# Scaled identities made in four batches, and two small loads that trade queues, in a recurrent kernel on one core

## The diff under test

VectorE makes the identities for stages 1, 2, 3 and 4 as batches of 1, 2, 3 and 4, each raising the count `onto_ready` by one. The last batch, the copy into `hT` and the transpose into `hB` move into step 0, behind `next_q(0, 2)`. TensorE waits for count 3 ahead of stage 3's injection and for count 4 ahead of stage 4's, in the steps with `par` 1. The load of `bsrc` (8 KB) moves from SyncE's queue, ahead of `wih`, to ScalarE's; that of `gridn` (32 KB) from ScalarE's to SyncE's, between `wih` and `whh`.

```diff
@@ SyncE
-            sp.dma_start(bsrc[:, :], gate_b).then_inc(ld_bias, 16)
             sp.dma_start(wih[:, :, :, :], w_ih).then_inc(ld_ih, 16)
+            sp.dma_start(gridn[:, :], cond.rearrange("b (q f) -> (b q) f", f=64)).then_inc(ld_grid, 16)
             sp.dma_start(whh[:, :, :, :], w_hh).then_inc(ld_hh, 16)
@@ ScalarE
-            act.dma_start(gridn[:, :], cond.rearrange("b (q f) -> (b q) f", f=64)).then_inc(ld_grid, 16)
+            act.dma_start(bsrc[:, :], gate_b).then_inc(ld_bias, 16)
@@ TensorE, step
                 pe.wait_ge(q_kept, t * 4 + 1)
+                if par:
+                    pe.wait_ge(onto_ready, 3)
                 inject(3, 0, z[:, 2, :], True)
...
                 pe.wait_ge(q_kept, t * 4 + 2)
+                if par:
+                    pe.wait_ge(onto_ready, 4)
                 inject(4, 0, z[:, 3, :], True)
@@ VectorE, step
                 next_q(t, 2)
+                if t == 0:
+                    for n in range(6, 10):
+                        ins = scaled_identity(n)
+                    ins.then_inc(onto_ready, 1)
+                    nc.vector.tensor_copy(hT[:, :], condT[:, :]).then_inc(hT_ready, 2)
+                    nc.vector.transpose(hB[:, :], condT[:, :]).then_inc(h0_ready, 1)
@@ VectorE, ahead of the steps
             cubic(0, 1)
-            for n in range(1, len(ONTO)):
+            for n in range(1, 3):
                 ins = scaled_identity(n)
             ins.then_inc(onto_ready, 1)
-            nc.vector.tensor_copy(hT[:, :], condT[:, :]).then_inc(hT_ready, 2)
-            nc.vector.transpose(hB[:, :], condT[:, :]).then_inc(h0_ready, 1)
+            for n in range(3, 6):
+                ins = scaled_identity(n)
+            ins.then_inc(onto_ready, 1)
```

## What the kernel has to compute

```python
def rk4_step(q, p, drive):                      # layer 0, 32 times; dq_i, dp_i from
    dq = q - q**3 / 3 - p + drive + tanh(q) @ coupling.T + bias   # four stages
    dp = EPSILON * (q + ALPHA - BETA * p)
    ...
def cell(h, x):                                 # layer 1 (GRU), 32 times
    i_r, i_z, i_n = split(x @ W_ih + b_ih); h_r, h_z, h_n = split(h @ W_hh + b_hh)
    r, z = sigmoid(i_r + h_r), sigmoid(i_z + h_z)
    h = (1 - z) * tanh(i_n + r * h_n) + z * h
...
x = x + L0(cond, cond, x); x = x + L1(cond, x)
x = x + L2(x, cond)        # linear interpolation along the features at the grid
x = x + L3(x, cond)        # block attention with one query, layer norm
```

## The kernel as it stood

| what | value |
|---|---|
| median of 3 runs | 191.59 us (190.98 to 191.89) |
| the profiled execution's own time | 191.21 us |
| its span | 189.4 us |
| PE busy | 171.3 us (90%) |
| DVE busy | 146.7 us (77%) |
| ACT busy | 130.7 us (69%) |
| POOL busy | 130.2 us (69%) |
| chain that ended last | PE 64%; DVE 19%; issue 6%; ACT 3%; POOL 3%; DMA 3%; SPq 1% |
| DMA | 9.69 MB, mean 51 GB/s |

### Profiler output for the unedited kernel

How to read it: one execution, slowest core, us unless ns; L and a number is a source line. 1 busy time by engine, 2 the same in 40 slices (tenths; PEclk the granted TensorE clock), 3 DMA queues, 4 the chain that set the end, 5 groups by cost and what they waited for, 6 DMA issues and landing times.

```text
span 189.4 us, 18751 instructions
## 1 busy us (share of the span) xinstructions
PE 171.3 (90%) x8065; PEld 119.8 (63%) x8065; DVE 146.7 (77%) x791; ACT 130.7 (69%) x581; POOL 130.2 (69%) x342
## 2 busy tenths in 40 slices
PE   7755999999999999999999999999999989998820
PEld 6434776676667776677667676766667756655610
DVE  2743888888888888888888888888888875227995
ACT  5442778887788887888888788877878889433310
POOL 3532567878888888888888788877767771625483
PEclk9999999999999999999999999999999999999985
DMA  5901304130002000200200020006400000000014
GB/s 145 362 12 61 116 0 147 64 111 0 0 3 111 0 0 19 95 0 2 82 30 0 2 112 0 0 3 206 126 2 0 0 2 5 2 3 0 0 55 166
DMA packets 5080, 9.69 MB, mean 51 GB/s; under 512 B 1080, under 2 KB 3136, under 8 KB 5056
## 3 DMA queue, kind: packets, MB, share of 16 engines
q1 hardware_dynamic: 4048, 8.76, 13.4%
q10 hardware_dynamic: 1008, 0.68, 1.2%
HBM read 8.36 MB, written 1.08 MB: 50 GB/s over the span
## 4 chain that ended last, share of the span: by engine, by line
PE 64%; DVE 19%; issue 6%; ACT 3%; POOL 3%; DMA 3%; SPq 1%; DVEq 0%; POOLq 0%
PE p_x L508 21%; PE p_x L500 18%; PE p_gru L526 9%; PE p_gru L520 8%; DVE p_x L928 5%; PE p_x L621 3%; DMA wih<-in_w_ih_dram 3%; DVE q L936 2%; ACT t_full L378 2%; DVE p_x L912 2%; DVE base L915 2%; PE p_x L535 2%; PE p_gru L515 2%; DVE p_x L930 1%; PE p_gru L650 1%
## 5 line engine op out<-in xcount | busy, mean ns | idle before, releaser
L508 PEld LDWEIGHTS p_x<-t_full,coup 128*32 128x32 f32 x4096 | 46.4, 111 | 29.4 <-ACT t_full L378 28.2
L508 PE MATMUL p_x<-t_full,coup 128*32 128x32 f32 x4096 | 59.8, 198 | 2.1 <-issue 1.1
L378 ACT ACTIVATE t_full<-p_x 128x64 f32<-128x64 f32 x127 | 28.5, 224 | 28.5 <-DVE p_x L928 23.7
L500 PE MATMUL p_x<-z,onto 128*32 128x64 f32 x1024 | 42.4, 229 | 2.3 <-issue 1.3
L500 PE MATMUL p_x<-q,onto 128*32 128x64 f32 x1536 | 42.2, 219 | 0.0
L520 PE MATMUL p_gru<-wih,x 128*32 128x192 f32 x528 | 36.0, 329 | 2.7 <-issue 1.5
L526 PE MATMUL p_gru<-whh,hT 128*32 128x192 f32 x528 | 35.9, 333 | 0.3 <-DVE hT L978 0.3
L333 ACT ACTIVATE dist<-ixb,kon 128x256 f32<-128x256 f32 x64 | 31.9, 501 | 0.1
L500 PEld LDWEIGHTS p_x<-q,onto 128*32 128x32 f32 x1536 | 31.7, 110 | 0.0
L928 DVE SCALAR_TENSOR_TENSOR p_x<-p_x,g 128x64 f32<-128x64 f32 x96 | 21.5, 224 | 9.5 <-PE p_x L508 5.1
L500 PEld LDWEIGHTS p_x<-z,onto 128*32 128x32 f32 x1024 | 23.9, 108 | 7.2 <-issue 2.8
(11 more groups left out here) (111 smaller groups left out, 298.3 us busy)
## 6 DMA issues: line engine op xcount, KB each, us to landing
ixb<-grid_scratch SPq DMA_DIRECT2D x8, 512.0 KB, 3.7
wih<-in_w_ih_dram SPq DMA_DIRECT2D x1, 768.0 KB, 5.5
whh<-in_w_hh_dram SPq DMA_DIRECT2D x1, 768.0 KB, 7.0
out_dram<-drv SPq DMA_DIRECT2D x4, 128.0 KB, 1.7
out_dram<-drv ACTq DMA_DIRECT2D x4, 128.0 KB, 1.7
xT<-in_x_dram SPq DMA_DIRECT2D x1, 448.0 KB, 4.1
coup<-in_coup_t_dram SPq DMA_DIRECT2D x1, 256.0 KB, 3.3
xT<-in_x_dram SPq DMA_DIRECT2D x1, 256.0 KB, 3.0
```

The source lines that it names most:

```text
L378: nc.scalar.activation(t_full[:, :], src, ACT.Tanh).then_inc(t_ready, 1)
L500: nc.tensor.matmul(bank[s][32 * j:32 * j + 32, :], onto[:, ONTO.index((s, k)), 32 * j:32 * j + 32], source, start=first, stop=False, skip_ ...
L508: ins = nc.tensor.matmul(bank[s][32 * j:32 * j + 32, 32 * rnn:32 * rnn + 32], coup[:, rm, P * rnn + 32 * j:P * rnn + 32 * j + 32], t_full[ ...
```

## Measured

Change in run time: +0.51%.

| what | before | after |
|---|---|---|
| median of 8 runs | 191.92 us (190.98 to 192.43) | 192.75 us (192.27 to 193.38) |
| ratio, 95% interval | | 1.0051 (1.0034 to 1.0068) |
| the profiled execution's own time | 191.21 us | 193.38 us |
| its span | 189.4 us | 191.6 us |
| PE busy | 171.3 us (90%) | 173.0 us (90%) |

The kernel is 0.5% slower. The two traces lie 2.2 us apart in span and the medians only 0.83 us: the profiled run after is the longest of its eight, the one before one of its kernel's shorter. The traces therefore tell where time moves; how much it is worth, the ratios tell.

A forecast was written before the change was run, and what follows sets the result against it. The prediction took the load of wih, not the identities, to bound the first 12 us, where the change acts once. Wih landing 0.2 to 0.4 us earlier, with waits free, summed to -0.25 us: 191.3 us, range 190.3 to 192.2.

The forecast's parts named there:

- Earlier identities buy nothing: First 12 us: bringing stage 2's identities forward by 1.8 us only lengthens TensorE's wait for wih, which lands at 8.01 us.
- The last four identities and the two copies fall where VectorE has time: After stage 2 in the first pass: about 1.04 us of identities fall where VectorE waits for stage 3's coupling anyway.
- wih, issued 0.43 us earlier, lands 0.2 to 0.4 us earlier: At the start: bsrc's issue leaves the slot ahead of wih; 0.2 to 0.4 us of the 0.43 counts as landing time.
- The added waits have no price: Two waits in every second step, 32 executions, met at once after the first pair; 1.15 us in both neighbouring steps.
- The 1.50 us of "issue" may keep part of the gain: TensorE's stall at 9.63 us may keep part of the gain if what it waits for does not come earlier.
- The strongest way to a slower end: First pass: longer loop and new load order grow the 1.50 us stall by about 1 us; slower by over 0.5%: 0.13.

## Review

### Why the prediction was wrong

The forecast was 191.3 us, 0.25 us faster; measured were 192.75 us against 191.92 us. The main cause of the loss, as far as it was isolated: two parts of the change, either of which is enough, lengthen TensorE's first two steps. The two added waits alone measured 1.0039 (1.0018 to 1.0059), the two moved loads alone 1.0031 (1.0012 to 1.0050); the whole change 1.0051, less than their sum. From the end of the second step on, all eleven traces take 168.6 to 168.9 us.

In the traces the loss is not in TensorE's three stretches of "issue" in the first pass (3.86 us in sum before, 3.85 us after), but in wih's landing, 0.74 us later, and in what lies on the chain between that landing and the third stretch's end, TensorE's work for the most part. Without the stretches this took 6.88 us before and 8.13 us after, with a granted clock of 0.50 in part of it. It took 6.87 to 6.88 us in the four traces with the clock at 1.00 there (before, early identities, bsrc alone moved, gridn alone moved), and 7.91 to 9.46 us in the five with a stretch at 0.50: the whole change, the moved loads alone, the added waits alone (9.46 us), and the batches with their waits, traced twice. The kernels of these five measured 0.28% to 0.51% slower, the other three at most 0.20%. No run varied the clock by itself, so this is read from single traces and not shown by an experiment. The traced run after the change is also the longest of its eight, 2.2 us above the traced run before where the medians differ by 0.83 us, so its sizes are upper ends.

- *Earlier identities buy nothing, since TensorE then waits for wih.* Right. With the two identities of stage 2 counted early, the other seven left ahead of step 0 and one wait added, the ratio was 0.9998 (0.9981 to 1.0015).
- *The last four identities and the two copies fall where VectorE has time.* Right: the four ended at 10.64 us, while TensorE stood until 12.47 us. The rows it was read from show the identities alone; in the trace before, VectorE stood idle there for 2.11 us, until stage 3's coupling.
- *wih, issued 0.43 us earlier, lands 0.2 to 0.4 us earlier.* Wrong in sign. Issued at 2.10 instead of 2.54 us, it took 6.65 instead of 5.47 us and landed at 8.75 instead of 8.01 us. Nor did it land earlier with the loads alone (8.48) or with only bsrc moved (8.59).
- *The added waits have no price, since a neighbouring step with such waits takes the same 1.15 us.* This is the step that failed hardest. The steady steps indeed cost no more (168.8 us from the second step's end with the waits alone, 168.7 before), though the 1.15 us could not show it: they run from stage 1's coupling to stage 2's, and the added waits stand behind that. The price is paid in the first pass through the loop, which steady steps do not show: the second step ended at 22.11 instead of 20.71 us. With 1.0039 the waits alone cost as much as the batches, the moved copies and the waits together (1.0028 and 1.0039 in two measurements).
- *The 1.50 us of "issue" may keep part of the gain.* It was treated as a fixed delay. It ends with what is read here as a fetch of TensorE's own program: a 16 KB packet on an instruction queue began about a microsecond later after the change, and TensorE resumed at 12.47 instead of 11.14 us. With the later loads held back until wih had landed, the packet began 2 to 3 us sooner and the stretch fell from 2.10 to 0.32 us, so the loads in flight do delay the read.
- *The strongest way to a slower end: the first pass's stall grows by about 1 us, to 192.6 us.* The number came within 0.15 us, by luck: an end slower by over 0.5% had been given 0.13, and the stall is not what carried it. The first stretch grew by 0.60 us, the second shrank by 1.07 us, the third grew by 0.46 us.

What stays open: by which way two waits that are met at once, or two moved loads, bring the lower clock and the later landing (8.44 us with the waits alone, against 8.01), and how much of the medians' loss that explains. Both traces of the batches with their waits had a stretch at 0.50 and are yet of the shortest of twelve runs each (191.03 and 191.56 us), as their stretches of "issue" were only 1.27 and 0.78 us in sum. Nor does the mean clock order the runs with the waits alone (the shortest, 191.71 us, had 0.985, the longest, 193.32 us, 0.992); but that mean takes in the low clock at the end of a run too (0.76 from 175 us on in the trace before), and so says little of the first pass. Open too is how the loads' share splits between bsrc (1.0012, 0.9997 to 1.0028) and gridn (1.0020, 1.0003 to 1.0037). That the changed kernel and the kernel before take the same time with the later loads held back (1.0002 and 0.9998) fits a loss in the first pass; it does not say which mechanism, since whh's landing at 12.61 us (12.54 in the kernel before) then hides what lies ahead of it; in that kernel's trace this took in a granted clock of 0.50 from 10 to 12 us.

### What to carry to other kernels

Cost an instruction added to a long loop in the loop's first pass as well as in a steady step: in the kernel before, the first two steps end at 20.7 us, and the other 30 take (155.1 - 20.7) / 30 = 4.5 us each, and nearly all of the loss was in the first two. A stretch of "issue" that occurs in the first pass only should be looked up among the instruction packets of the DMA view before it is taken for a constant. And issuing a large load a slot earlier while other loads fill the engines need not land it earlier.

### What the runs showed of the hardware that was not expected

- In the first pass TensorE resumed 2.4 to 2.9 us after a 16 KB packet on the instruction queue began (before and after the change), and the end of that pass need not follow the data. With the batches and their waits alone wih landed at 9.20 us instead of 8.01 us, and TensorE came through the third stall at 18.38 us instead of 18.75 us.
- The landing of one and the same load varies widely: 768 KB of wih, with the same loads issued ahead of it, took 5.47, 5.47, 5.92, 6.68 and 7.28 us in five traces of four kernels that differ only in identities, copies and waits; the last two are of one kernel.
- Idle stretches of 1.84 us and 2.10 us were followed by a granted clock of 0.50 in the changed kernel, where the work up to the next stretch of "issue" took 1.14 us longer; that stretch was then 1.07 us shorter. With bsrc alone moved, idle stretches of 1.36 and 1.87 us left the clock at 1.00.
